# Group 0 projected from unscaled x, with 1/rms multiplied onto the projections, in a gated scan and binary FFN

### What is the reference?

```python
h = x * rsqrt(mean(x * x, -1) + 1e-5) * w_norm
u, z = split(h @ W_in.T, 2)               # 256 columns each
u = silu(u)
lam = sigmoid(u @ W_dt.T + b_dt)
s[t] = lam[t] * s[t-1] + (1 - lam[t]) * u[t]   # along each sequence
y = (s * silu(z)) @ W_out.T
x1 = layernorm(x + (x + y))
hid = gelu(x1 @ binarized(w1).T + b1)     # 512 columns, alpha * sign(w1)
out = layernorm(x1 + x1 + hid @ binarized(w2).T + b2)   # over the 128 of each token
```

### What was edited?

Group 0 is no longer scaled before it is turned. PE turns `x_sb` directly, projects it, and DVE multiplies the four finished banks in place with a tile that holds 1/rms of every token in every partition. PE spreads that tile with four transposes (`spread_rms`), and ACT copies it to SBUF. Silu of group 0 waits for the multiplication.

Beside that: the row scalings of groups 1 to 3 go from DVE to ACT, and the squares of group 3 from ACT to DVE; the layer norm's eps enters through three constant columns of the statistics, so that the additions on DVE (`vare`) go; the offsets -mean/std are made on POOL in two steps; one scan of 512 replaces two of 256, with `lam` zero at the first token of each sequence; the dummy matmuls have 64 columns in place of 128; some layer norms change between ACT and DVE; and the order of the calls of all engines is new.

```diff
-    steps = [("u", 0, 0), ("u", 0, 1), ("z", 0, 0), ("z", 0, 1), ("l", 0, 1), ("l", 0, 0), ("u", 1, 0), ("u", 1, 1),
+    steps = [("u", 0, 0), ("u", 0, 1), ("z", 0, 0), ("z", 0, 1), ("l", 0, 1), ("u", 1, 1), ("u", 1, 0), ("z", 1, 0),
...
-    squares_by_scalar = [3]
-    squares_by_vector = [0, 1, 2]
+    squares_by_scalar = []
+    squares_by_vector = [0, 1, 2, 3]
...
         # POOL
+            for stats, eps in ((stats1, 4.0 * LN_EPS), (stats2, LN_EPS)):
+                nc.gpsimd.memset(stats[:, :, 6:8], 0.0)
+                nc.gpsimd.memset(stats[:, :, 8:9], D * eps).then_inc(eps_ready, 1)
+            nc.gpsimd.memset(lam_by_seq[:, :, :, :, 0:1], 0.0).then_inc(lam_started, 1)
...
+            def offset1(g):
+                nc.gpsimd.tensor_scalar(neg1[:, g], mv1[:, g, :, 0], -1.0, None, ALU.mult).then_inc(negated, 1)
...
+                nc.gpsimd.tensor_tensor(shift1[:, g], neg1[:, g], rstd1[:, g], ALU.mult).then_inc(shift1_ready[g], 1)
...
         # ACT
+            def copy_rms():
+                n = unit("r", 0)
+                act.wait_ge(rows_ready, n + 1)
+                nc.scalar.activation(rms_row, rows[n % ROW_BANKS][:].rearrange("p j t -> p (j t)"),
+                                     ACT.Copy).then_inc(rms_spread, 1)
...
             split_in(0)
+            x_high_first(0)
             halve_bdt()
             split_in(1)
-            x_high_first(0)
+            x_high_first(1)
             split_dt()
-            x_high_first(1)
-            sums_of_squares(3)
+            copy_rms()
+            scale_rows(1)
             silu("u", 0, 0)
             silu("u", 0, 1)
+            x_high(1)
+            sign_w1()
+            sign_w2()
             silu("z", 0, 0)
-            sign_w2()
-            sign_w1()
             silu("z", 0, 1)
             gate(0, 1)
+            scale_rows(2)
+            silu("u", 1, 1)
+            silu("u", 1, 0)
+            silu("z", 1, 0)
             gate(0, 0)
...
         # PE
             def turn_x_first(half):
...
-                    pe.wait_ge(xs_ready[0], j + 1)
-                    last = nc.tensor.transpose(dst[:, i * P:(i + 1) * P], xs[:, 0, j], ident[:])
+                    last = nc.tensor.transpose(dst[:, i * P:(i + 1) * P], x_sb[:, 0, half * JH + i], ident[:])
+            def spread_rms():
+                dst = free_rows(unit("r", 0))
+                for j in range(J):
+                    pe.wait_ge(rms_ready[0], j + 1)
+                    last = nc.tensor.transpose(dst[:, j], rms_inv[:, 0, j:j + 1].to_broadcast([P, P]), ident[:])
+                last.then_inc(rows_ready, 1)
...
-                    nc.tensor.matmul(wide[0][:, 0:P], ones[:], ones[:], start=True, stop=True)
+                    nc.tensor.matmul(wide[0][:, 0:P // 2], ones[:], ones[:, 0:P // 2], start=True, stop=True)
...
             project_first_high("u", 0, 0)
+            project_first_high("u", 0, 1)
+            spread_rms()
             project_first_high("u", 1, 0)
...
             project_gate(0, 1)
+            project_in("u", 1, 1)
+            project_in("u", 1, 0)
+            project_in("z", 1, 0)
             project_gate(0, 0)
...
         # DVE
+            def scale_first(kind, c):
+                dst = wide[nth[kind, 0, c] % BANKS][:]
+                dve.wait_ge(rms_spread, 1)
+                dve.wait_ge(chunk_ready, nth[kind, 0, c] + 1)
+                nc.vector.tensor_tensor(dst, dst, rms_row, ALU.mult).then_inc(scaled, 1)
...
             mean_squares(0, 0, 2)
             mean_squares(0, 2, 4)
-            scale_rows(0, 0, 2)
             split_in_low(0)
-            scale_rows(0, 2, 4)
-            mean_squares(1)
             x_low_first(0)
             split_in_low(1)
+            mean_squares(1)
+            x_low_first(1)
             split_dt_low()
-            x_low_first(1)
-            scale_rows(1)
+            scale_first("u", 0)
+            scale_first("u", 1)
+            scale_first("z", 0)
+            scale_first("z", 1)
```

More of the change, by code:

```diff
@@ L41, in gated_scan_then_binary_ffn @@
     PIECES = [[(0, 4)], [(0, 4)], [(0, 2), (2, 4)], [(0, 2), (2, 3), (3, 4)]]
[L42 to L46, removed]
+    STORES = [(0, [0]), (1, [0]), (2, [1]), (2, [0]), (3, [0]), (3, [2]), (3, [1])]
+    rows_order = [("r", 0, 0), ("a", 0, 0), ("s", 0, 0), ("s", 1, 0), ("s", 2, 0), ("y", 0, 0), ("s", 3, 0), ("y", 1,
+                  0), ("y", 2, 1), ("y", 2, 0), ("y", 3, 0), ("y", 3, 2), ("y", 3, 1)]
+    assert len(rows_order) == G + 2 + sum(len(p) for p in PIECES)
     ROW_BANKS = 2
@@ L52, in gated_scan_then_binary_ffn, with emptied @@
     TURN_BANKS = 2
+    SCANS = 1
+    X1B = 1
     JH = J // 2
     HALF = JH * P
-    squares_by_scalar = [3]
-    squares_by_vector = [0, 1, 2]
+    squares_by_scalar = []
+    squares_by_vector = [0, 1, 2, 3]
     split_gate = {2}
     WARM = 10
+    offsets = [(1, 0, 0), (1, 2, 0), (1, 3, 0), (2, 2, 1), (2, 2, 0)]
+    scale_order = [("u", 0), ("u", 1), ("z", 0), ("z", 1)]
     def unit(kind, g, piece=0):
         return rows_order.index((kind, g, piece))
+    def emptied(n):
+        return sum(kind != "r" for kind, of, piece in rows_order[:n + 1])
     def tiles_before(g, i):
@@ L127, in gated_scan_then_binary_ffn @@
         xs = sb("xs", [P, 2, J, D])
+        rms_row = xs[:, 0].rearrange("p j t -> p (j t)")
         hT_hi = sb("hT_hi", [P, G, GT], F32R)
@@ L135, in gated_scan_then_binary_ffn @@
         lam = sb("lam", [P, 2, C, GT])
+        lam_by_seq = lam[:].rearrange("p g c (b t) -> p g c b t", t=SEQ)
+        t_by_seq = t[:].rearrange("p g c (b t) -> p g c b t", t=SEQ)
         s = sb("s", [P, 2, C, GT])
@@ L138, in gated_scan_then_binary_ffn @@
         v1 = sb("v1", [P, G, J, D])
-        stats1 = sb("stats1", [P, G, J, 6])
-        stats2 = sb("stats2", [P, G, J, 6])
+        stats1 = sb("stats1", [P, G * J, 9])
+        stats2 = sb("stats2", [P, G * J, 9])
         mv1 = sb("mv1", [P, G, J, 2])
-        vare1 = sb("vare1", [P, G, J])
         rstd1 = sb("rstd1", [P, G, J])
         shift1 = sb("shift1", [P, G, J])
+        neg1 = sb("neg1", [P, G, J])
+        neg2 = sb("neg2", [P, G, J])
         x1 = sb("x1", [P, G, J, D])
@@ L197, in gated_scan_then_binary_ffn @@
         var2_ready = sem("var2_ready")
-        vare1_ready = sem("vare1_ready")
-        vare2_ready = by_piece("vare2_ready")
+        eps_ready = sem("eps_ready")
+        negated = sem("negated")
+        lam_started = sem("lam_started")
+        scaled = sem("scaled")
+        rms_spread = sem("rms_spread")
         rstd1_ready = sem("rstd1_ready")
@@ L279, in inverse_deviation1, with offset2 @@
             def inverse_deviation1(g):
-                pool.wait_ge(vare1_ready, g + 1)
-                nc.gpsimd.tensor_tensor(rstd1[:, g], vare1[:, g], minus_half[:], ALU.pow).then_inc(rstd1_ready, 1)
+                pool.wait_ge(var1_ready, J * (g + 1))
+                nc.gpsimd.tensor_tensor(rstd1[:, g], mv1[:, g, :, 1], minus_half[:], ALU.pow).then_inc(rstd1_ready, 1)
             def inverse_deviation2(g, i):
                 a, b = PIECES[g][i]
-                pool.wait_ge(vare2_ready[g][i], 1)
-                nc.gpsimd.tensor_tensor(rstd2[:, g, a:b], vare2[:, g, a:b], minus_half[:, a:b],
+                pool.wait_ge(var2_ready, tiles_before(g, i) + b - a)
+                nc.gpsimd.tensor_tensor(rstd2[:, g, a:b], mv2[:, g, a:b, 1], minus_half[:, a:b],
                                         ALU.pow).then_inc(rstd2_ready[g][i], 1)
+            def offset1(g):
+                nth_offset = offsets.index((1, g, 0))
+                nc.gpsimd.tensor_scalar(neg1[:, g], mv1[:, g, :, 0], -1.0, None, ALU.mult).then_inc(negated, 1)
+                pool.wait_ge(negated, nth_offset + 1)
+                pool.wait_ge(rstd1_ready, g + 1)
+                nc.gpsimd.tensor_tensor(shift1[:, g], neg1[:, g], rstd1[:, g], ALU.mult).then_inc(shift1_ready[g], 1)
+            def offset2(g, i):
+                a, b = PIECES[g][i]
+                nth_offset = offsets.index((2, g, i))
+                nc.gpsimd.tensor_scalar(neg2[:, g, a:b], mv2[:, g, a:b, 0], -1.0, None, ALU.mult).then_inc(negated, 1)
+                pool.wait_ge(negated, nth_offset + 1)
+                pool.wait_ge(rstd2_ready[g][i], 1)
+                nc.gpsimd.tensor_tensor(shift2[:, g, a:b], neg2[:, g, a:b], rstd2[:, g, a:b],
+                                        ALU.mult).then_inc(shift2_ready[g][i], 1)
             inverse_rms(0, 0, 2)
@@ L291, in _ @@
             inverse_rms(1)
+            inverse_rms(2)
             inverse_rms(3)
-            inverse_rms(2)
             inverse_deviation1(0)
+            offset1(0)
             inverse_deviation1(1)
             inverse_deviation1(2)
+            offset1(2)
             inverse_deviation2(0, 0)
             inverse_deviation1(3)
+            offset1(3)
             inverse_deviation2(1, 0)
+            inverse_deviation2(2, 1)
+            offset2(2, 1)
             inverse_deviation2(2, 0)
```

(221 more changed lines are left out.)

48 lines of the change are left out of this document (17 added, 31 removed), and 8 rows, old and new, of the table steps.

### What did one profiled run look like?

How to read it: one execution, slowest core, us unless ns; L and a number is a source line. 1 busy time by engine, 2 the same in 40 slices (tenths; PEclk the granted TensorE clock), 3 DMA queues, 4 the chain that set the end, 5 groups by cost and what they waited for, 6 DMA issues and landing times.

```text
span 69.7 us, 1267 instructions
## 1 busy us (share of the span) xinstructions
PE 63.2 (91%) x374; PEld 51.8 (74%) x374; DVE 57.4 (82%) x186; ACT 47.7 (68%) x93; POOL 16.1 (23%) x25
## 2 busy tenths in 40 slices
PE   4998999999999999999999999999999999999000
PEld 4993894468466988788759759988889998999000
DVE  0069992999999999999999999989975889198860
ACT  5135589999588934499999695589699427960400
POOL 4052509300000000610006207000514005304640
PEclk9999999999999999999999999999999999999995
DMA  0879999000000000000000000000000130008043
GB/s 0 220 152 346 305 337 258 0 0 0 5 9 0 0 0 0 0 5 0 0 0 0 0 0 9 0 0 0 0 0 0 43 112 9 0 0 226 4 121 101
DMA packets 7046, 3.95 MB, mean 57 GB/s; under 512 B 768, under 2 KB 6784, under 8 KB 7040
## 3 DMA queue, kind: packets, MB, share of 16 engines
q1 hardware_dynamic: 6752, 3.87, 19.5%
q10 hardware_dynamic: 288, 0.00, 0.2%
HBM read 2.82 MB, written 1.05 MB: 56 GB/s over the span
## 4 chain that ended last, share of the span: by engine, by line
PE 81%; DMA 5%; DVE 3%; SPq 3%; POOLq 1%; issue 1%; POOL 1%; DVEq 0%
PE rows L612 21%; PE wide L569 15%; PE rows L584 10%; PE wide L600 5%; PE wide L602 5%; DMA x_sb<-in_x 5%; PE wide L526 4%; PE wide L525 4%; PE wide L528 4%; PE turn L592 3%; PE turn L503 2%; PE wide L545 2%; PE wide L557 1%; PE wide L556 1%; PE wide L560 1%; DVE square L712 1%
## 5 line engine op out<-in xcount | busy, mean ns | idle before, releaser
L612 PE MATMUL rows<-bw2T,hid 128*128 128x128 f32 x128 | 15.1, 276 | 0.0
L612 PEld LDWEIGHTS rows<-bw2T,hid 128*128 128x128 f32 x128 | 14.8, 192 | 0.3
L344 ACT ACTIVATE hid<-wide,b_sb,alpha 128x512 f32<-128x512 f32 x16 | 11.6, 777 | 3.1 <-PE wide L602 3.1
L281 POOL TENSOR_TENSOR rstd<-vare,minus_half 128x4 f32<-128x4 f32 x4 | 5.2, 1306 | 28.7 <-DVE vare L807 28.7
L569 PE MATMUL wide<-u,wdt_sb 128*128 128x512 f32 x24 | 11.2, 595 | 0.1
L782 DVE TENSOR_TENSOR_SCAN s<-lam,s 128x256 f32<-128x256 f32 x16 | 9.9, 671 | 0.1
L286 POOL TENSOR_TENSOR rstd<-vare,minus_half 128x2 f32<-128x2 f32 (+2 forms) x7 | 5.4, 768 | 15.0 <-DVE vare L851 14.9
L584 PEld LDWEIGHTS rows<-wout_sb,z 128*128 128x128 f32 x64 | 7.7, 191 | 0.4 <-issue 0.2
L584 PE MATMUL rows<-wout_sb,z 128*128 128x128 f32 x64 | 7.8, 275 | 0.0
L344 ACT ACTIVATE t<-wide,half_bdt 128x512 f32<-128x512 f32 x8 | 5.5, 693 | 2.9 <-PE wide L560 1.8
L569 PEld LDWEIGHTS wide<-u,wdt_sb 128*128 128x128 f32 x24 | 4.5, 189 | 4.0 <-issue 3.2
(11 more groups left out here) (78 smaller groups left out, 120.1 us busy)
## 6 DMA issues: line engine op xcount, KB each, us to landing
x_sb<-in_x SPq DMA_DIRECT2D x3, 256.0 KB, 4.3
w_sb<-in_w SPq DMA_DIRECT2D x2, 256.0 KB, 5.4
out_y<-v SPq DMA_DIRECT2D x2, 256.0 KB, 2.5
out_y<-v SPq DMA_DIRECT2D x3, 128.0 KB, 1.8
x_sb<-in_x SPq DMA_DIRECT2D x2, 128.0 KB, 2.6
win_sb<-in_W_inT SPq DMA_DIRECT2D x2, 128.0 KB, 2.9
wdt_sb<-in_W_dtT SPq DMA_DIRECT2D x1, 256.0 KB, 4.0
w1T_sb<-in_w1T SPq DMA_DIRECT2D x1, 256.0 KB, 4.8
```

Source lines behind the costliest of these rows:

```text
L281: nc.gpsimd.tensor_tensor(rstd1[:, g], vare1[:, g], minus_half[:], ALU.pow).then_inc(rstd1_ready, 1)
L344: nc.scalar.activation(dst, wide[i % BANKS][:], func, **more).then_inc(chunk_taken, 1)
L612: last = nc.tensor.matmul(dst[:, j - a], hid[:, g % 2, c, j * P:(j + 1) * P], bw2T[:, c], start=(c == 0), stop=(c == HC - 1))
```

### How long did it take before?

| quantity | before |
|---|---|
| time, median of 3 (lowest to highest), us | 72.11 (71.8 to 72.35) |
| profiled execution: its own time, us | 71.53 |
| profiled execution: span, us | 69.7 |
| PE busy, us (share of the span) | 63.2 (91%) |
| DVE busy | 57.4 (82%) |
| ACT busy | 47.7 (68%) |
| POOL busy | 16.1 (23%) |
| PE's share of the chain that ended last | 81% |
| one DVE operation on 128x512 (L774), ns | 686 |
| one ACT Silu of 128x512 (L344, u), ns | 597 |

### What was expected?

PE was taken to bound the kernel, without a gap from the first gate projection at 10.96 us to 64.64 us. 72.11 - 0.35 (start) - 0.15 (behind PE's end) = 71.6 us, range 70.5 to 72.9 us.

### Did it help?

New time over old: 1.0196, so slower.

The changed kernel is slower, by about 2%: 73.69 us median of four runs (72.97 to 74.07) against 72.0 us (71.8 to 72.35), a ratio of 1.0196 with a 95% interval of 1.0101 to 1.0291.

What follows compares the result with a forecast made beforehand.

Steps and rivals of the forecast that it cites:

- PE projects earlier: At the first projections: taking 1/rms off the way to them lets PE start them earlier; u scaled by about 9.8 us.
- The change leaves the matmuls of that stretch as they are: PE's unbroken run from the first gate projection, 10.96 us, to 64.64 us: gains only at its start and behind its end.
- The way of 1/rms back to Silu: Before the first gate projection: copy, DVE multiplications, ACT scalings, then Silu's pair ending near 10.95 instead of 11.30, gaining 0.35 us.
- The term for the split of W_dt: On ACT before the copy of the spread 1/rms: split ending at 7.80 us, so the copy should end near 8.4.
- Behind PE's end: After PE's last matmul: one addition of 0.15 us leaves the path, a gain of 0.15 us.
- The named way to be slower: ACT's eight added scalings delay banks and turned x; PE loses about 1.2 us, kernel 73.0 us; slower by over 1%: 0.24.

### Why was the prediction wrong?

The forecast was 71.6 us, slightly faster, range 70.5 to 72.9. Measured were 73.69 us, 2% slower than before (ratio 1.0196, interval 1.0101 to 1.0291). The main cause is a small line and a small move, both of which the forecast put at nothing without a reason: the dummy matmuls with half their columns, behind which PE made the first projections at little more than half its rate, and the offset of group 0's first layer norm, which took 1.9 us in two steps on POOL in place of 0.15 us on DVE. With both put back, and all the rest of the change kept, the kernel took 71.49 us against 71.87, a ratio of 0.9979 (0.9943 to 1.0014), no longer distinguishable from the kernel before.

**"PE projects earlier."** The forecast took the first projections as soon as their data was there, at the rate of the kernel before, and had u scaled by 9.8 us. This is the step that failed most. With 64 columns in place of 128 the dummy matmuls still follow each other at 0.23 us and still end at 5.5 us, but the rate behind them is that of 1.2 GHz, the lower level, until about 10.6 us: neighbouring 256-column matmuls start 0.21 us apart, against 0.12 us before. DVE's first multiplication by 1/rms then waits for PE until 10.27 us, Silu starts at 11.00 us in place of 9.9, and the first gate projection begins at 12.29 us, 1.33 us later than before. With the dummy matmuls back at 128 columns and nothing else changed it began at 10.87 us and the ratio fell from 1.0196 to 1.0105; and the halving alone, put into the kernel before, made that slower by 0.76% (0.39 to 1.13). The Trainium skill, "TensorE: Matmul & The Clock Gate", section "What's actually happening", says that the slow clock is the default and that activity releases it; the trace fits that, as the first projections start 0.12 us apart behind dummy matmuls of 128 columns and 0.21 us apart behind those of 64.

**"The change leaves the matmuls of that stretch as they are, so it can gain only where the stretch begins and behind its end."** The matmuls are the same, but the stretch has new holes. The forecast did not follow the new route of group 0's first layer norm: the power on POOL (1.35 us, 1.42 before), then two steps there for the offset, new in the change (0.92 and 0.99 us in the run with the dummy matmuls back at 128 columns), then ACT, then the transposes of x1, ahead of which PE stood 0.72 us in that run. With full dummy matmuls and the offset back on DVE, where it takes 0.13 us, that gap was 0.27 us and the ratio fell from 1.0105 to 0.9979. That the steps are slow because of where they stand is read from the traces: each ran into one of DVE's scans and ended about when it did, while the same negation took 0.23 us where no scan ran. No run moves the scans alone. The Trainium skill, "GPSIMD Engine Reference", section "Specifications", lists POOL's SBUF interfaces as shared with VectorE, with contention for DVE instructions that have two SBUF inputs; the scans read two, and the trace agrees. Moved to POOL in the kernel before, where it meets no scan (0.28 and 0.62 us) and ACT is busy until after it, the same offset cost nothing (ratio 0.9992).

**The way of 1/rms back to Silu,** over the copy, DVE's multiplication and ACT's scalings, was to gain 0.35 us. Its mechanism was right: with the dummy matmuls at 128 columns the copy, the four scalings of group 1 (0.32 us each, 0.3 to 0.4 forecast) and Silu follow each other on ACT. The term for the split of W_dt was too small: in that profile the split waited for W_dt's transfer and ended at 8.53 us in place of 7.80, Silu's pair at 11.21 in place of 10.95, and of the 0.35 us there remained 0.09 (the gate projection at 10.87 against 10.96). The start of that split varies, from 7.53 to 8.29 us in four profiles of the changed order and from 7.04 to 7.54 us in three of the order before. An earlier gate projection bought by another order on ACT was lost: with Silu moved ahead of the scalings and of the split it started at 10.40 us, and the kernel took 73.91 us, since group 1 then came too late.

**Behind PE's end.** Forecast were 0.15 us for the last addition of eps, which falls away. The stretch from PE's last matmul to the end went from 5.06 to 4.42 us, 0.64 us less; with the last two pieces the sum, the statistics and the aggregate of one are now done before those of the next. In the kernel before, the addition on the chain was the one before the last, of 0.17 us; the last ended at 66.23 us, while POOL was busy with the power of the piece before until 66.26 us. No run separates the additions from the order. This is the one clear gain of the change that the runs show, and in the kernel with both causes put back it pays for the 0.57 us by which PE still ends later (65.21 against 64.64), a remainder that no run takes apart.

**The named way to be slower** gave 73.0 us by ACT's eight added scalings, which would delay banks and PE. Its time came near by luck; its mechanism did not show: in the run with the dummy matmuls at 128 columns ACT was busy throughout 11 to 17 us, and PE lost about 0.2 us there: the three matmuls of u of group 1 take 0.90 us (12.59 to 13.49) in place of 0.70, which is over before the added scalings of group 2 begin at 14.14 us. Behind them PE's operations follow each other without a hole until 33.81 us. The chain that ended last in that run does pass through ACT's scalings of groups 2 and 3 and then over DVE to the late layer norm; whether they made it later no run tests, but with them left on ACT and the two causes put back no loss remained.

### What carries over to other kernels?

Cutting the columns of dummy matmuls that hide behind a load may free no time (here 4.53 us with 64 columns, 4.25 to 4.64 with 128) and leave the engine at its lower rate for the first real work, so look at the starts of the first real matmuls, not at the clock column. A tiny operation moved to an idle engine has to be priced in its place: what runs beside it on another engine (0.92 us against 0.23 here), and what stands right behind it. And a gain at the start counts only if the next group is ready behind it.

### What had not been expected of the hardware

- Twenty rows of dummy matmuls took 4.53 us with 64 columns, and 4.25 to 4.64 us with 128, but the rate behind them differed: 256-column matmuls started 0.21 us apart until 9.1 to 10.9 us in the three profiles with 64 columns, and 0.12 us apart with 128.
- The granted clock in the profile of the changed kernel read 1.00 throughout, also where 256 columns took 0.21 us.
- A negation of 128x4 elements on POOL took 0.23 us where no scan ran and 0.92 us where it ran into a DVE scan of 1.2 us.
